# Graph recommender on eight cores: the rows' bit values computed by ScalarE in the prologue and kept in DRAM

## Chip, cores and metric

The kernel runs on the 8 NeuronCores of one Trainium2 chip. Every core runs the same program on its own 128 of the 1024 (user, item) pairs; there is no traffic between the cores. The metric is the device time in microseconds (us) of the slowest core.

## What is computed

A light graph convolution over 37,500 nodes (12,500 users, 25,000 items) and 375,000 edges (row, col, value), of which only the batch's scores are wanted. The reference, cut to what matters:

```python
all_emb = concatenate([user_emb, item_emb])            # 37500 x 64
acc = e = all_emb
for _ in range(3):                                     # three hops
    e = segment_sum(vals[:, None] * e[cols], rows)     # sparse matrix times e
    acc = acc + e
light_out = acc / 4
user_lm = 0.1 * (phi3 @ phi4) @ ulm_t + 0.9 * phi2 @ ulm_t
gamma_id = sum(light_out[users] * light_out[12500 + items], axis=1)
gamma_lm = sum(user_lm[users] * item_lm[items], axis=1)
return 0.5 * gamma_id + gamma_lm
```

## The kernel before

The kernel goes backwards from the batch. The nodes of the batch form a group of up to 64. The edges lie as 128 lanes of W = 2944 columns. For each of three levels it finds, among all edges, those whose row is in the set of nodes wanted, lists them by lane, and carries weights along them (a hop): level 0 finds the edges that end in the batch, level 1 those that end in the sources of these, level 2 the next ones. The number of groups is read from the data; in the profiled execution the loop over groups runs once.

**Prologue.** SyncE loads rows, cols and values (lines 404 to 409). ScalarE copies them into records, writes the rows' low seven bits (`row_low_digits`), their upper digits (`row_words`) and a packed copy of rows and columns to DRAM (lines 623 to 637), and then waits for the first list. VectorE makes the rows' 16-bit copy `word` (line 1059). SyncE writes zeros to the two tables of weights with 74 DMAs (line 433) and then asks for the first chunks of the next pass.

**The compares with the nodes (level 0).** For each pair of the group's nodes VectorE compares `word` with one node (line 1344, 128x2944) into one of two buffers `equal`, and TensorE adds each buffer into six PSUM banks (line 905, six matmuls). VectorE refills a buffer once TensorE has read it. GpSimd writes the descending numbers `keys` (an iota, line 596) ahead of the first gathers. Before the list is made VectorE waits for a handful of semaphores in one place (lines 1354 to 1357).

**Listing (levels 0 and 1).** VectorE picks the eight largest keys of each lane (lines 1114 to 1118), GpSimd gathers their records (line 525, eight indirect DMAs), VectorE enters them in the list (line 1124 onward) and picks the next eight in the meantime.

**A pass (levels 1 and 2).** A bitmap of the wanted nodes holds ten node-buckets of 128 in a word. A pass goes over 46 chunks of 8192 edges, four units of 2048 each. For a unit ScalarE (line 700), or for 18 of 48 units VectorE (lines 1069, 1070, 1072: three `tensor_scalar` over 128x1024 sixteen-bit elements), spreads the low digits into steps; TensorE looks the words up (line 822), VectorE masks them (line 1083, one a unit) and TensorE gathers each edge's own word (line 834). Behind chunk 3 of the first pass stands hop 0 (`carry_level`), in which VectorE, ScalarE, TensorE and GpSimd work in turn, GpSimd with indirect DMAs (lines 501 and 485).

**The bit of each edge.** A pass leaves for every edge the word of its row's bucket; the bit that counts is 2^((row // 128) mod 10). These values are made once in a group. GpSimd does it in `bits_of_rows` (lines 578 to 586), behind its part of hop 0, in seven operations over 128x2944, each of which waits for the one before: scale, add and subtract a large number (which rounds), scale, round, times -10, add, and shift into the exponent. ScalarE turns the result into sixteen-bit integers `bit_mask` at the end of the first pass (lines 755 to 757), and VectorE takes the semaphore `s_bits` before it does the AND with the words (lines 1330 to 1333). `bit_mask` is scratch space for the compaction of the last level, so a further group would need it anew; for that `raw_rows` is loaded again at the end of a group (line 449). SyncE, ScalarE, VectorE and GpSimd each take their own instructions strictly in the order of the code.

## Time and profile before

| | us |
|---|---|
| median of three runs | 1920.35 |
| lowest, highest | 1911.18, 1930.12 |
| the profiled execution | 1910.83 |
| its span on the slowest core (core 0) | 1909.1 |
| spans of cores 1 to 7 | 1841.0, 1863.1, 1815.6, 1729.7, 1835.1, 1806.7, 1898.5 |

The span reaches from the first to the last instruction of a core; 1.7 us of the execution lie around it. The time is that of the slowest core, so a change counts if it shortens core 0. The cores differ since their nodes have different numbers of edges. The order of the work on core 0 in us of the span: prologue and compares to 103, listing of level 0 to 157, first pass with hop 0 in it from 160 to 494, listing of level 1, second pass with hop 1 in it to about 951, and then the last level, a long series of gathers by GpSimd.

### The profile page before, as it was taken

To read this page: it belongs to the slowest core of one execution; us is meant where nothing else is said; L and a number is where in the kernel's file an instruction comes from. 1 tells how busy PE (TensorE), PEld (TensorE's weight loads), DVE (VectorE), ACT (ScalarE), POOL (GpSimd) and SP (SyncE) were. 2 spreads that over 40 slices of the span, in tenths; PEclk is the share of its full clock that TensorE was granted. 3 is DMA by queue.
4 is the path that set the end of the run, shared out by engine and by line. 5 is a ranking of instruction groups with operands and counts; after the bars stand their busy time and mean duration, and the time that the engine had idled before them with its cause. 6 is when DMAs were issued, how large, how long until landed. Compare 5 with 4: busy or idle time off the path is not lost. (4 is left out here: it accounts for less than half of the span.)

```text
span 1909.1 us, 17817 instructions; the slowest of 8 cores (1729.7 to 1909.1 us)
## 1 busy us (share of the span) xinstructions
PE 537.1 (28%) x4098; PEld 266.4 (14%) x4098; DVE 899.9 (47%) x1769; ACT 612.5 (32%) x794; POOL 907.3 (48%) x837
## 2 busy tenths in 40 slices
PE   1924205656212455664320010101101101111111
PEld 0301102222000222322120000001001000000001
DVE  5676299989895678685577079610000000000000
ACT  5005216989202687686300111111111111111111
POOL 0033591000362333344202688767667666767664
PEclk9965555555555555555555555555555555555555
DMA  7975206989301577675230100211111111111110
GB/s 251 348 203 115 35 28 203 279 247 270 111 1 29 156 226 215 203 221 125 64 86 8 23 18 17 71 23 24 22 22 26 23 22 23 25 21 26 21 23 16
DMA packets 110644, 184.71 MB, mean 97 GB/s; under 512 B 29357, under 2 KB 76717, under 8 KB 97645
## 3 DMA queue, kind: packets, MB, share of 16 engines
q1 hardware_dynamic: 79853, 157.05, 26.9%
q0 software_dynamic: 30288, 24.66, 8.6%
q10 hardware_dynamic: 432, 2.26, 0.3%
q14 instruction: 52, 0.43, 0.1%
q8 instruction: 19, 0.31, 0.1%
HBM read 155.70 MB, written 28.18 MB: 96 GB/s over the span
## 5 line engine op out<-in xcount | busy, mean ns | idle before, releaser
L700 ACT ACTIVATE work<-lists,step_bias 128x2048 f16<-128x2048 uint8 x230 | 439.0, 1989 | 133.7 <-ACTq L393 126.8
L535 POOL DMA_INDIRECT work<-emb,last_idx x296 | 297.5, 1005 | 246.4 <-POOLq L393 156.2
L537 POOL DMA_INDIRECT work<-weights,last_idx x296 | 299.5, 1012 | 90.2 <-issue 74.7
L1083 DVE SCALAR_TENSOR_TENSOR work<-work,digits,psum 128x512 f16<-128x512 uint8 x368 | 264.7, 739 | 135.4 <-DVEq L393 118.5
L842 PE MATMUL psum<-work 128*64 128x64 f32 x592 | 98.3, 321 | 812.9 <-issue 609.7
L684 ACT ACTIVATE work<-work,last_cvr 128x64 f32<-128x64 f32 x296 | 86.9, 340 | 715.7 <-ACTq L393 380.9
L822 PE MATMUL psum<-work,step_map 128*32 128x512 f16 x1472 | 226.4, 601 | 107.4 <-PEq L393 91.4
L1457 DVE TENSOR_TENSOR light<-light,psum 64x256 f32<-64x256 f32 x1 | 0.4, 414 | 536.8 <-DVEq L393 536.8
L525 POOL DMA_INDIRECT found<-edge_records,at_i x72 | 77.2, 1072 | 310.5 <-POOLq L393 291.3
L842 PEld LDWEIGHTS psum<-work 128*64 128x64 f32 x592 | 74.3, 216 | 837.1 <-issue 837.1
L501 POOL DMA_INDIRECT weights<-hop_work,dst x40 | 65.7, 1643 | 191.9 <-POOLq L393 144.2
L834 PE MATMUL psum<-select,work 128*128 128x4 f16 x1472 | 95.8, 170 | 210.5 <-PEq L393 203.2
L834 PEld LDWEIGHTS psum<-select,work 128*128 128x128 f16 x1472 | 69.0, 106 | 378.9 <-issue 378.9
L1070 DVE TENSOR_SCALAR work<-lists,lane_high 128x1024 f16<-128x1024 int16 x138 | 87.6, 635 | 0.9 <-issue 0.9
L1072 DVE TENSOR_SCALAR work<-work,lane 128x1024 f16<-128x1024 int16 x138 | 82.1, 595 | 0.0
L1069 DVE TENSOR_SCALAR work<-lists 128x1024 int16<-128x1024 int16 x138 | 76.3, 553 | 1.7 <-DVEq L393 1.4
L642 ACT ACTIVATE rcv<-lists 128x12 f32 (+1 forms) x14 | 2.8, 203 | 227.9 <-ACTq L393 227.9
L485 POOL DMA_INDIRECT hop_work<-emb,rc_i x56 | 57.4, 1024 | 19.5 <-issue 15.8
L822 PEld LDWEIGHTS psum<-work,step_map 128*32 128x32 f16 x1472 | 46.5, 101 | 125.5 <-issue 119.3
L1268 DVE TENSOR_REDUCE rounds_f<-psum 1x1 f32<-1x128 f32 x3 | 0.8, 279 | 130.1 <-DVEq L393 85.9
L483 POOL DMA_INDIRECT hop_work<-weights,rc_i x40 | 40.2, 1004 | 42.9 <-POOLq L393 31.0
L905 PE MATMUL psum<-hop_work,ident_h 128*128 128x512 f16 x228 | 53.6, 382 | 17.6 <-PEq L393 16.1
(265 smaller groups left out, 809.5 us busy)
## 6 DMA issues: line engine op xcount, KB each, us to landing
lists<-row_low_digits SPq DMA_DIRECT2D x92, 1024.0 KB
work<-row_words SPq DMA_DIRECT2D x368, 64.0 KB
weights<-zeros SPq DMA_DIRECT2D x72, 256.0 KB, 10.4
work<-emb,last_idx POOLq DMA_INDIRECT x296
work<-weights,last_idx POOLq DMA_INDIRECT x296
edge_records<-lists SPq DMA_DIRECT2D x1, 4416.0 KB, 16.1
lists<-rows SPq DMA_DIRECT2D x2, 1472.0 KB, 12.9
lists<-vals SPq DMA_DIRECT2D x2, 1472.0 KB, 20.3
```

The source lines that it names most:

```text
L525: pool.indirect_dma_start(found[:, b, j, :], None, recs_dram, bass.IndirectOffsetOnAxis(at_i[:, b, j:j + 1], 0)).then_inc(s_found[b], 16)
L535: pool.indirect_dma_start(last_source[:, t, j, :], None, emb, bass.IndirectOffsetOnAxis(last_col(t, j), 0)).then_inc(s_last_got[t], 16)
L537: pool.indirect_dma_start(last_weight[:, t, j, :], None, weights[1], bass.IndirectOffsetOnAxis(last_row(t, j), 0)).then_inc(s_last_got[t], 16)
L684: last = act.activation(last_scaled[:, t, j, :], last_source[:, t, j, :], ACT.Copy, scale=last_v(t, j))
L700: act.activation(steps[:, b, :].rearrange("p (a s k) -> p a s k", s=2, k=64), low[:, h, u * UNIT:(u + 1) * UNIT].rearrange("p (a k s) -> p ...
L822: last = pe.matmul(map_bank[i % MAP_BANKS][r * WORD_LANES:(r + 1) * WORD_LANES, :], step_map[:, :], spread[:, b, r * RUN:(r + 1) * RUN], s ...
L834: last = pe.matmul(word_bank[h % 2][:, at:at + RUNS], masked[:, i % 2, c * P:(c + 1) * P], select[:, 0 if i in VECTOR_UNITS else 1, :], st ...
L842: last = pe.matmul(out_sums, last_weight[:, t, j, :], last_scaled[:, t, j, :], start=False, stop=False, skip_group_check=True)
L1069: dve.tensor_scalar(even_digits[:, b, :], pairs, P - 1, None, ALU.bitwise_and).then_inc(s_even_digits, 1)
L1070: dve.tensor_scalar(apart[:, :, 1, :], pairs.rearrange("p (a k) -> p a k", k=64), lane_high[:, 0:1], 0.5, ALU.is_ge, ALU.subtract)
L1072: dve.tensor_scalar(apart[:, :, 0, :], even_digits[:, b, :].rearrange("p (a k) -> p a k", k=64), lane[:, 0:1], 0.5, ALU.is_ge, ALU.subtrac ...
L1083: dve.scalar_tensor_tensor(masked[:, i % 2, :], word_of[:, h, u * RUN:(u + 1) * RUN], digits[:, 0:1], map_bank[i % MAP_BANKS][:, :], ALU.i ...
```

## The change

The seven GpSimd operations behind hop 0 are gone. ScalarE computes the same values in its prologue, behind the DMA of the packed rows and ahead of its wait for the first list: nine activations (Copy with a scale and a bias) over 128x2944, of which the first seven wait each for the one before. Between the seventh and the eighth GpSimd does the one addition of two tensors. The rounding is done in two activations, as each adds one constant. The ninth writes `bit_mask`, and ScalarE sends it to a new DRAM tensor `row_bits` (128x2944, sixteen bits, 736 KB). `bucket` and `tens` lie in fields 2 and 3 of the tile `lists`. VectorE's `take` of `s_bits` at the end of the first pass is gone; in its place it waits for the landed DMA (`s_bits` at 17) before the listing of level 0. The reload at the end of a group fetches `row_bits` (736 KB) into `bit_mask` in place of the rows (1472 KB).

```diff
@@ SyncE, end of a group
                 take(sp, s_reload, 1)
+                sp.wait_ge(s_bits, 17)
                 sp.wait_ge(s_rows16, 17)
                 sp.dma_start(word[:, :], rows16_dram).then_inc(s_reloaded, 16)
-                sp.dma_start(raw_rows, rows).then_inc(s_reloaded, 16)
+                sp.dma_start(bit_mask[:, :], bits_dram).then_inc(s_reloaded, 16)
@@ GpSimd
-            def bits_of_rows():
-
-                step(pool.tensor_scalar(bucket, raw_rows, P / 2 - 0.25, 1.0 / P, ALU.subtract, ALU.mult))
-                whole(bucket)
-                step(pool.tensor_scalar(keys[:, :], bucket, BITS / 2 - 0.25, 1.0 / BITS, ALU.subtract, ALU.mult))
-                whole(keys[:, :])
-                step(pool.tensor_scalar(keys[:, :], keys[:, :], -float(BITS), None, ALU.mult))
-                step(pool.tensor_tensor(bucket, bucket, keys[:, :], ALU.add))
-                pool.tensor_scalar(bucket.bitcast(i32), bucket, 127.0, float(1 << 23), ALU.add, ALU.mult).then_inc(s_bucket, 1)
-
             landed(s_rows, 16 * 2, s_batch_here)
-            pool.wait_ge(s_rows_raw, 16)
+            pool.wait_ge(s_tens, 1)
+            pool.tensor_tensor(bucket, bucket, tens, ALU.add).then_inc(s_bucket, 1)
             pool.wait_ge(s_recs_dram, 16)
             pool.wait_ge(s_groups, 1)
...
                     add_level(level)
-                    if level == 0:
-                        bits_of_rows()
@@ ScalarE, prologue
             act.dma_start(packed_dram, field(1).bitcast(i32)).then_inc(s_packed, 16)
+            def step(ins):
+                ins.then_inc(s_bucket, 1)
+                take(act, s_bucket, 1)
+            def whole(x):
+                step(act.activation(x, x, ACT.Copy, bias=float(3 << 22)))
+                step(act.activation(x, x, ACT.Copy, bias=-float(3 << 22)))
+            step(act.activation(bucket, raw_rows, ACT.Copy, scale=1.0 / P, bias=0.25 / P - 0.5))
+            whole(bucket)
+            step(act.activation(tens, bucket, ACT.Copy, scale=1.0 / BITS, bias=0.25 / BITS - 0.5))
+            whole(tens)
+            act.activation(tens, tens, ACT.Copy, scale=-float(BITS)).then_inc(s_tens, 1)
+            take(act, s_bucket, 1)
+            step(act.activation(bucket.bitcast(i32), bucket, ACT.Copy, scale=float(1 << 23), bias=float(127 << 23)))
+            act.activation(bit_mask[:, :], bucket, ACT.Copy).then_inc(s_bits, 1)
+            act.wait_ge(s_bits, 1)
+            act.dma_start(bits_dram, bit_mask[:, :]).then_inc(s_bits, 16)
@@ ScalarE, end of the first pass
-                    if hop == 0:
-                        take(act, s_bucket, 1)
-                        act.activation(bit_mask[:, :], bucket, ACT.Copy).then_inc(s_bits, 1)
@@ VectorE, end of the first pass
-                if level == 1:
-                    take(dve, s_bits, 1)
@@ VectorE, before the listing of level 0
                             dve.wait_ge(s_packed, 18)
+                            dve.wait_ge(s_bits, 17)
                             dve.wait_ge(s_rows16, 17)
```

ScalarE in the prologue, from the packing of rows and columns to the loop over groups. Before:

```order
L634 ACTIVATE lists<-lists 128x2944
L635 ACTIVATE lists<-lists 128x2944
L637 DMA rows_and_sources<-lists 128x2944 [waits s_packed]
L735 TENSOR_LOAD groups_i [waits s_groups]
L735 ISA x2
L736 UNCONDITIONAL_BRANCH
```

In the changed kernel, from the same DMA on (`lists` holds all the fields; line 632 reads the rows, 634 starts the tens, 638 shifts into the exponent):

```order
L620 DMA rows_and_sources<-lists 128x2944 [waits s_packed]
L632 ACTIVATE lists<-lists 128x2944
L629 ACTIVATE lists<-lists 128x2944 [waits s_bucket]
L630 ACTIVATE lists<-lists 128x2944 [waits s_bucket]
L634 ACTIVATE lists<-lists 128x2944 [waits s_bucket]
L629 ACTIVATE lists<-lists 128x2944 [waits s_bucket]
L630 ACTIVATE lists<-lists 128x2944 [waits s_bucket]
L636 ACTIVATE lists<-lists 128x2944 [waits s_bucket]
L638 ACTIVATE lists<-lists 128x2944 [waits s_bucket]
L639 ACTIVATE bit_mask<-lists 128x2944 [waits s_bucket]
L641 DMA row_bits<-bit_mask 128x2944 [waits s_bits]
L739 TENSOR_LOAD groups_i [waits s_groups]
```

Nine activations and one DMA stand between the packed rows' DMA and the read of the number of groups.

GpSimd ahead of the loop over groups and at its start, in the changed kernel; before, the same rows stood there without the TENSOR_TENSOR, and the read of groups_i waited for s_rows_raw too:

```order
L569 DMA batch_rows<-emb,n_i 128x64
L479 ISA [waits s_rows]
L574 TENSOR_TENSOR lists<-lists 128x2944 [waits s_tens]
L577 TENSOR_LOAD groups_i [waits s_groups,s_recs_dram]
L577 ISA x2
L578 UNCONDITIONAL_BRANCH
L581 IOTA keys 128x2944
L528 DMA found<-edge_records,at_i 128x3 [waits s_at0]
```

The addition stands ahead of the iota that fills `keys`, which now comes behind it.

GpSimd behind hop 0, that is, during the first pass. Before:

```order
L516 COMPARE_AND_BRANCH
L476 ISA [waits s_got1]
L580 TENSOR_SCALAR lists<-lists 128x2944
L576 TENSOR_SCALAR lists<-lists 128x2944 [waits s_pool]
L582 TENSOR_SCALAR keys<-lists 128x2944 [waits s_pool]
L576 TENSOR_SCALAR keys<-keys 128x2944 [waits s_pool]
L584 TENSOR_SCALAR keys<-keys 128x2944 [waits s_pool]
L585 TENSOR_TENSOR lists<-lists,keys 128x2944 [waits s_pool]
L586 TENSOR_SCALAR lists<-lists 128x2944 [waits s_pool]
L596 IOTA keys 128x2944
L525 DMA found<-edge_records,at_i 128x3 [waits s_at0]
```

In the changed kernel:

```order
L519 COMPARE_AND_BRANCH
L479 ISA [waits s_got1]
L581 IOTA keys 128x2944
L528 DMA found<-edge_records,at_i 128x3 [waits s_at0]
L528 DMA found<-edge_records,at_i 128x3 x7
```

Of the eight operations over 128x2944 that stood between hop 0 and the gathers of level 1, the iota is left.

## Rows read from the trace of the kernel before

**Rows 1.** Spans by core: span and mean granted clock of TensorE.

```profile
core 0: 1909.1 us, clock 0.533
```

**Rows 2.** Windows, core 0: first all engines, then line 1083 alone (the masks).

```profile
234.00:305.00 71.00, 12.49 (x128) 4.86 (x128) 70.03 (x35) 10.89 (x6) 59.87 (x8) 0.50 0.18 57
...
234.00:305.00 71.00, 9.88 (x14) 0.50 0.18 57
305.00:376.00 71.00, 43.45 (x61) 0.50 0.94 278
```

**Rows 3.** Timeline of GpSimd behind hop 0: start us, us, engine, line, operation.

```profile
234.45 10.15 POOL L580 TENSOR_SCALAR lists<-lists 128x2944 f32<-128x2944 int32 x1 [4.16 <-DMA hop_work<-emb,rc_i]
244.79 10.12 POOL L576 TENSOR_SCALAR lists<-lists 128x2944 f32<-128x2944 f32 x1 [0.19 <-POOLq L393]
...
283.54 6.38 POOL L585 TENSOR_TENSOR lists<-lists,keys 128x2944 f32<-128x2944 f32 x1 [0.18 <-POOLq L393]
...
292.83 2.70 POOL L596 IOTA keys<- 128x2944 int32 x1
```

**Rows 4.** Timeline of VectorE in the same stretch and just behind it.

```profile
235.64 9.24 DVE L1069 TENSOR_SCALAR work<-lists 128x1024 int16<-128x1024 int16 x1
244.80 10.39 DVE L1070 TENSOR_SCALAR work<-lists,lane_high 128x1024 f16<-128x1024 int16 x1
...
266.73 9.08 DVE L1069 TENSOR_SCALAR work<-lists 128x1024 int16<-128x1024 int16 x1
275.73 7.91 DVE L1070 TENSOR_SCALAR work<-lists,lane_high 128x1024 f16<-128x1024 int16 x1
283.56 6.64 DVE L1072 TENSOR_SCALAR work<-work,lane 128x1024 f16<-128x1024 int16 x1
...
292.96 2.85 DVE L1070 TENSOR_SCALAR work<-lists,lane_high 128x1024 f16<-128x1024 int16 x1
...
298.23 0.41 DVE L1069 TENSOR_SCALAR work<-lists 128x1024 int16<-128x1024 int16 x1
298.56 0.47 DVE L1070 TENSOR_SCALAR work<-lists,lane_high 128x1024 f16<-128x1024 int16 x1
```

**Rows 5.** Timelines of ScalarE and VectorE at the end of the first pass.

```profile
488.91 2.64 ACT L757 ACTIVATE bit_mask<-lists 128x2944 int16<-128x2944 f32 x1
...
491.72 0.23 DVE L1088 CAST word<-psum 128x64 int16<-128x64 f32 x1 [0.69 <-DVEq L393]
```

**Rows 6.** Timeline of ScalarE in the prologue; ACTq is its DMA issue.

```profile
23.51 4.13 ACT L625 ACTIVATE lists<-lists 128x2944 f32<-128x2944 f32 x1 [4.24 <-DMA lists<-vals]
...
45.27 0.33 ACTq L637 DMA_DIRECT2D rows_and_sources<-lists  x1
```

**Rows 7.** Compares, line 1344 (ns min/median/max); VectorE behind them; GpSimd's iota.

```profile
L1344 DVE TENSOR_SCALAR hop_work<-word,ends x38: 980/986/1159, 48.0 to 101.7; 128x2944 f16<-128x2944 int16 x38
...
104.49 0.26 DVE L1358 TENSOR_SCALAR lists<-zeros,lane 128x72 f32<-128x72 f32 x1 [1.80 <-DVEq L393]
...
49.36 3.00 POOL L596 IOTA keys<- 128x2944 int32 x1 [26.34 <-issue]
```

**Rows 8.** TensorE: timeline of its first compares; a window behind the last one.

```profile
49.13 7.04 PE L905 MATMUL psum<-hop_work,ident_h 128*128 128x512 f16 x20 [16.14 <-PEq L393]
...
109.00:110.00 1.00, 0.00 (x0) 0.50 1.07 187
```

**Rows 9.** DMA issues: size, median us from issue to landing.

```profile
rows_and_sources<-lists ACTq DMA_DIRECT2D x1, 1472.0 KB, 11.2
```

**Rows 10.** Timelines of GpSimd and VectorE in the listing of level 0.

```profile
133.02 0.95 POOL L525 DMA_INDIRECT found<-edge_records,at_i  x1 [7.79 <-POOLq L393]
...
147.98 0.95 POOL L525 DMA_INDIRECT found<-edge_records,at_i  x1 [2.52 <-POOLq L393]
...
131.56 0.17 DVE L1124 CAST src_i<-found 128x8 int32<-128x8 f32 x1 [1.10 <-DVEq L393]
...
147.27 0.17 DVE L1124 CAST src_i<-found 128x8 int32<-128x8 f32 x1 [3.89 <-DVEq L393]
```

More of the change, by code:

```diff
@@ L84, in rec_kernel @@
     word_dram = nc.dram_tensor("row_words", (P * W,), u8, kind="Internal").ap()
+    bits_dram = nc.dram_tensor("row_bits", (P, W), i16, kind="Internal").ap()
     packed_dram = nc.dram_tensor("rows_and_sources", (P, W), i32, kind="Internal").ap()
@@ L141, in rec_kernel @@
         bucket = field(2)
+        tens = field(3)
         in_list = carver(lists[:, 6 * FIELD:9 * FIELD])
@@ L346, in rec_kernel @@
         s_bitmap, s_differ = sem("s_bitmap"), sem("s_differ")
-        s_pool, s_work_free, s_lm_here = sem("s_pool"), sem("s_work_free"), sem("s_lm_here")
+        s_tens, s_work_free, s_lm_here = sem("s_tens"), sem("s_work_free"), sem("s_lm_here")
         s_packed, s_reloaded = sem("s_packed"), sem("s_reloaded")
@@ L567, in _ @@
                                         bass.IndirectOffsetOnAxis(n_i[:, side:side + 1], 0)).then_inc(s_rows, 16)
-            def step(ins):
-                ins.then_inc(s_pool, 1)
-                take(pool, s_pool, 1)
-            def whole(x):
-                step(pool.tensor_scalar(x, x, float(3 << 22), float(3 << 22), ALU.add, ALU.subtract))
-            def bits_of_rows():
-                step(pool.tensor_scalar(bucket, raw_rows, P / 2 - 0.25, 1.0 / P, ALU.subtract, ALU.mult))
-                whole(bucket)
-                step(pool.tensor_scalar(keys[:, :], bucket, BITS / 2 - 0.25, 1.0 / BITS, ALU.subtract, ALU.mult))
-                whole(keys[:, :])
-                step(pool.tensor_scalar(keys[:, :], keys[:, :], -float(BITS), None, ALU.mult))
-                step(pool.tensor_tensor(bucket, bucket, keys[:, :], ALU.add))
-                pool.tensor_scalar(bucket.bitcast(i32), bucket, 127.0, float(1 << 23), ALU.add, ALU.mult).then_inc(s_bucket, 1)
             landed(s_rows, 16 * 2, s_batch_here)
-            pool.wait_ge(s_rows_raw, 16)
+            pool.wait_ge(s_tens, 1)
+            pool.tensor_tensor(bucket, bucket, tens, ALU.add).then_inc(s_bucket, 1)
             pool.wait_ge(s_recs_dram, 16)
```

## The prediction

> **What bounds the kernel now.** I read the spans by core first. The time is core 0's span of 1909.1 us [rows 1] and 1.7 us around it, 1910.8 in all. The chain that ended last says nothing here, since it stops at the last operations, so I went to where the change works: windows over the first pass, then the timelines of GpSimd, VectorE and ScalarE in it, and at last the prologue, which takes the work over.
>
> The windows hold the main reading. In the 71 us from 234 to 305 VectorE is busy for 70.03 us and yet makes only 14 masks; in the next 71 us it makes 61, one for each unit of the pass [rows 2]. Busy time alone would hide that. In the first of the two stretches the DMA engines idle (share 0.18), in the second they work at 0.94: everything else waits for VectorE. The timelines tell why. From 234.45 GpSimd runs the seven operations of the bit values [rows 3], and each spread operation of VectorE that starts beside one lasts until it ends: line 1070 starts at 244.80 and takes 10.39 us beside a GpSimd operation of 10.12 us from 244.79; line 1072 takes 6.64 us beside one of 6.38 us; with GpSimd quiet they take 0.41 and 0.47 us [rows 3, 4]. The masks between them (line 1083) keep their pace. So GpSimd's work looks hidden, as nobody waits for its result before 489, but its use of memory holds VectorE up, and VectorE sets the pass.
>
> That is also what the Trainium skill says in "SBUF — State Buffer", section "Who interferes with whom": VectorE and GpSimd share a pair of ports; a VectorE operation in a two-port mode, as `tensor_scalar` can be, and a GpSimd operation exclude each other for the length of a whole instruction. By that rule the removed stall is real, and the one addition that stays on GpSimd costs VectorE as well; the trace agrees in both directions.
>
> **The gain: GpSimd's seven operations behind hop 0.** Six spread operations are held. Their excess over 0.41 (line 1069) or 0.47 us (lines 1070, 1072) is 8.83 + 9.92 + 9.92 + 8.67 + 7.44 + 6.17 = 50.9 us (one of the 9.92 is line 1072, at 255.11, which repeats the row at 244.80) [rows 4]. A second way through the same stretch: 14 masks in place of 61 are 47 short, and 47/61 of 71 us is 54.7 us [rows 2]. It counts the iota's stall too. Bounds 50 and 54.7; I take 50.9. The iota of `keys` stays: it holds one spread operation for 2.85 - 0.47 = 2.4 us now [rows 3, 4], and will start at about 234.5, 1.2 us before the first spread operation, so it may hold about 1.5 us. I give that 0.9 us back to the producers, which refilled their buffers during the stall and won't be quite as far ahead. At the end of the pass nothing is won: `bit_mask` was ready at 491.55, before VectorE's last copy at 491.72 [rows 5]. What lies behind the pass waits for nothing but VectorE, so it all moves forward by the gain. All cores' spans have the stretch, so whichever is slowest gains it.
>
> **ScalarE's nine activations.** ScalarE is free from 45.6 us [rows 6] until the first list at about 159. The nearest rows over 128x2944 are 2.64 us (f32 to int16, contiguous) [rows 5] and 4.13 us (f32 written in steps of three) [rows 6]. These are contiguous, so 2.64 and some 0.15 us of waiting each: seven take 19.5 us, to 65. GpSimd's addition takes 6.4 us [rows 3], to about 72, with up to 1 us of wait for a compare to end. Two more activations end at 78, and the DMA is issued. Landing: 1472 KB took 11.2 us in the same crowded stretch [rows 9]; this is half the size, so at most 90. VectorE needs it at 104.5 [rows 7]. At the upper end, with 4.13 + 0.15 us for each of nine, 10.15 for the addition [rows 3] and 11.2 for landing, it is 45.6 + 38.5 + 10.2 + 11.5 = 105.8, and by then VectorE itself is late by more than that (next part). So the new wait costs 0. Its cover is the compares; were it gone, listing and everything behind it would wait for the DMA. The added bytes are in the same queues as the zeros and the first chunks; they push them by a few us, but the pass starts at 160.
>
> **GpSimd's addition and the iota beside the compares.** VectorE's 38 compares run from 48.0 to 101.7, one every 1.45 us, of which VectorE works 0.99 [rows 7]; TensorE sets that pace and is only two buffers behind. Four terms:
> - The addition holds the next compare for its 6.4 us; 0.46 us of that is VectorE's gap in each turn: 5.9 us. The trace of the iota at 49.36 shows that the port changes hands inside the loop: it takes 3.00 us there, 2.70 with VectorE held [rows 3, 7].
> - TensorE then idles for over 5 us. Its granted clock stands at 0.50 (1.2 GHz) in the window from 109, 5 us behind the last compare's matmuls [rows 8]. And it starts slowly: the first 20 matmuls take 7.04 us, where the loop's mean is 1.45/6 = 0.24 us each, so 4.8 us: 2.2 us for a slow start [rows 7, 8]. I expect a second one: 2.2 us. "TensorE: Matmul & The Clock Gate" in the Trainium skill, section "What's actually happening", has the same rule against this change, that idleness halves the clock until the engine has been kept busy again; by it the term is 2.2 us, without it 0.
> - The iota, today at 49.36, falls into TensorE's slow first turns and costs nothing. It now comes behind the addition, at about 74: 2.7 - 0.46 = 2.2 us, of which about half lies under the slow turns: 1.2 us.
> - Together the compares end 9.3 us later (bounds 3 and 15: the addition at half, or at 10.15 us with every term full).
>
> Not all of it reaches the first pass. The first gather of records today waits for the DMA engines, which are loading chunks: GpSimd is idle for 7.79 us before its second gather and only 2.52 us before the next; VectorE is idle for 1.10 and 3.89 us at the same points [rows 10]. A later start meets quiet engines. That swallows up to 5 us on either engine; I take 4.5, as GpSimd reads the number of rounds in its gap. So 9.3 - 4.5 = 4.8 us reach the pass (bounds 0 and 10.5).
>
> **The reload at a group's end** is half as large; the loop runs once, and its reload is asked for long before the end. 0 us.
>
> **Sum.** -50.9 + 4.8 = -46.1 us on the profiled execution: 1910.8 becomes 1864.7. This execution lies low among those shown: the median of three is 1920.35, which would become 1874.3. I give 1868, between the two.
>
> **Rivals.**
> - *The clock stays low.* If TensorE, once idle, runs the rest of the compares at 1.2 GHz: at about 73 some 21 compares are left, each at most 1.45 us longer, 30 us. The compares end 36 us late, 31.5 reach the pass: 1910.8 - 50.9 + 31.5 = 1891. For it: the clock did fall after the compares [rows 8]. Against it: the same loop got faster from its slow start.
> - *The addition doesn't get in.* If VectorE's compares keep the port among themselves, GpSimd adds at 102.7. The bits have landed at 102.7 + 6.4 + 5.6 + 0.3 + 11.2 = 126.2, 21.7 us after VectorE asks for them, and this is the one case in which the new wait ends last. About 17 reach the pass: 1877. Against it: the iota at 49.36 got in with 0.3 us lost [rows 7].
> - *The stall isn't GpSimd's (slower).* The spread operations of lines 1069 to 1072 might be slow behind hop 0 for a reason of their own, such as buffers still being filled. Then they stay as they are, the gain is 0 and the prologue still pays 4.8: 1915.6, and 1921 at the bound. The kernel is slower once more than 46 of the 50.9 us remain. Against it: six ends that fall together with ends of GpSimd's operations within 0.3 us, and DMA engines idle meanwhile.
> - *The gain is handed back in the pass.* Without the pause, chunks have to arrive at 0.94 of the DMA engines from 234 on. But from 305 on they did just that, with the same four full buffers at the start. It would be worth a few us: 1869 on the profiled execution.
>
> **Chances.** Forecast, with the last rival in it, 0.87; clock low 0.04; addition shut out 0.05; stall not GpSimd's 0.04. The range takes in the bounds (gain 50 to 54.7, cost 0 to 10.5, that is 1856 to 1871 from the profiled execution), the shift by up to 10 us for the median, and the two rivals on the near side: 1852 to 1892. A measurement of this kernel can tell about 1% from no change, some 19 us. Faster by more than that: 0.94, which leaves out the fourth case and some of the first; within it 0.04; slower 0.02.
>
> **What would show it.** In the profile after: no VectorE operation of lines 1069 to 1072's successors above 3 us; about 60 masks in the 71 us behind hop 0; the first pass about 51 us shorter from the end of hop 0 to its last copy. In the prologue: nine activations of about 2.65 us from 45.6; an addition of 6.4 us at about 65 with one compare of about 7 us beside it; a few slow matmuls behind it; the last compare at about 111; the bits landed by 90 and no wait for them; the first pass starting near 165. Wrong would be: long spread operations that remain, a listing that waits for `row_bits`, or compares that go on at half pace.

## The result, and the profile after

The kernel got faster. The changed kernel takes 1866.77 us (median of 4 runs, 1857.25 to 1868.53), the kernel before on the same chip 1925.23 us (1911.18 to 1936.08): a ratio of 0.969, 95% interval 0.9615 to 0.9765. A second measurement, below, gives 0.9745 (0.9701 to 0.9789). The forecast of 1868 us lies within 0.1% of the first median, the forecast ratio on the profiled executions, 1864.7 / 1910.8 = 0.976, inside both intervals. Part of that closeness is luck: the forecast started from figures in which the kernel before took 1910.8 and 1920.35 us. The medians differ by 58.5 us here and by 44.6 us in the second measurement, where 46.1 us was forecast. Some executions are a few per cent slower than the rest; the ratios leave them out, the medians and ranges take them in.

The slowest core is core 0 again, and its span is 43.2 us shorter than in [rows 1]:

```profile
core 0: 1865.9 us, clock 0.535
```

The windows of the masks (now line 1084) over 71 us from 239, just ahead of the first mask behind hop 0, and over the next 71, as in [rows 2] (length, busy and count, clock, DMA share, GB/s):

```profile
239.00:310.00 71.00, 42.82 (x60) 0.50 0.85 271
310.00:381.00 71.00, 39.71 (x57) 0.50 0.84 256
```

Where 14 masks stood there are 60, and the DMA engines work at 0.85 in place of 0.18. The two stretches now look alike: what was special about the first has gone.

The timelines of GpSimd and VectorE at the same place, against [rows 3, 4]:

```profile
239.10 2.58 POOL L581 IOTA keys<- 128x2944 int32 x1 [2.88 <-DMA hop_work<-emb,rc_i]
...
239.67 0.75 DVE L1084 SCALAR_TENSOR_TENSOR work<-work,digits,psum 128x512 f16<-128x512 uint8 x1 [26.09 <-DVEq L395]
240.33 1.63 DVE L1070 TENSOR_SCALAR work<-lists 128x1024 int16<-128x1024 int16 x1
...
241.88 0.47 DVE L1071 TENSOR_SCALAR work<-lists,lane_high 128x1024 f16<-128x1024 int16 x1
```

Nothing above 3 us is left among the spread operations. One is still held: line 1070 at 240.33 lasts until the iota ends (239.10 + 2.58 = 241.68), 1.2 us more than its usual 0.43. The page's costliest groups say the same of the whole run. In each row: busy us, mean ns, idle before.

```profile
L1071 DVE TENSOR_SCALAR work<-lists,lane_high 128x1024 f16<-128x1024 int16 x138 | 67.1, 486 | 0.0
L1073 DVE TENSOR_SCALAR work<-work,lane 128x1024 f16<-128x1024 int16 x138 | 66.1, 479 | 0.0
...
L1070 DVE TENSOR_SCALAR work<-lists 128x1024 int16<-128x1024 int16 x138 | 59.9, 434 | 3.0 <-DVEq L395 1.4
```

Before, the same three groups of 138 took 87.6, 82.1 and 76.3 us on the page. 246.0 less 193.1 is 52.9 us, and the count of instructions is the same: this is time in which an operation was held and yet was booked as busy.

The prologue, first ScalarE and its DMA (timeline; then the DMA issue with KB and us to landing):

```profile
46.69 2.66 ACT L632 ACTIVATE lists<-lists 128x2944 f32<-128x2944 int32 x1 [0.40 <-ACT lists L618]
...
73.27 2.66 ACT L638 ACTIVATE lists<-lists 128x2944 int32<-128x2944 f32 x1 [7.25 <-ACTq L395]
76.05 2.66 ACT L639 ACTIVATE bit_mask<-lists 128x2944 int16<-128x2944 f32 x1
78.74 0.35 ACTq L641 DMA_DIRECT2D row_bits<-bit_mask  x1
```

```profile
row_bits<-bit_mask ACTq DMA_DIRECT2D x1, 736.0 KB, 8.1
```

The bits have landed at about 78.74 + 8.1 = 86.9 us. VectorE needs them for its first operation of the listing, which is at 111.87 (below). Then GpSimd, VectorE and TensorE around the addition (timelines; the row with x38 is the group of all the compares, now line 1342, with ns min/median/max):

```profile
66.11 7.04 POOL L574 TENSOR_TENSOR lists<-lists 128x2944 f32<-128x2944 f32 x1 [43.11 <-ACT lists L636]
73.10 3.31 POOL L581 IOTA keys<- 128x2944 int32 x1
...
65.92 0.99 DVE L1342 TENSOR_SCALAR hop_work<-word,ends 128x2944 f16<-128x2944 int16 x1 [0.36 <-DVEq L395]
67.35 10.73 DVE L1342 TENSOR_SCALAR hop_work<-word,ends 128x2944 f16<-128x2944 int16 x3 [0.45 <-DVEq L395]
...
49.15 19.30 PE L906 MATMUL psum<-hop_work,ident_h 128*128 128x512 f16 x78 [16.16 <-PEq L395]
...
74.08 2.61 PE L906 MATMUL psum<-hop_work,ident_h 128*128 128x512 f16 x6 [5.62 <-PEq L395]
77.34 34.20 PE L906 MATMUL psum<-hop_work,ident_h 128*128 128x512 f16 x144 [0.66 <-PEq L395]
```

```profile
L1342 DVE TENSOR_SCALAR hop_work<-word,ends x38: 968/986/6577, 48.0 to 109.0; 128x2944 f16<-128x2944 int16 x38
```

The chain reads straight down. GpSimd starts the addition at 66.11, beside a compare that ends at 66.91, and ends it at 73.15. The compare behind it, from 67.35, takes 6.58 us in place of 0.99: it ends 0.8 us behind the addition, so nearly all of its work was done after it. The iota, from 73.10 to 76.41, holds the next compare in the same way. TensorE runs out of compares and idles for 5.62 us. Its next six matmuls take 2.61 us, where six take 1.45 in the steady loop. The last compare starts at 109.0, 7.3 us later than in [rows 7].

TensorE's granted clock in windows of 2 us (length; PE, PEld, DVE, ACT, POOL busy and count; clock; DMA share; GB/s):

```profile
70.00:72.00 2.00, 0.00 (x0) 0.00 (x0) 2.00 (x1) 0.00 (x0) 2.00 (x1) 1.00 1.06 347
72.00:74.00 2.00, 0.00 (x0) 0.00 (x0) 2.00 (x2) 0.73 (x1) 2.00 (x2) 0.63 1.07 340
74.00:76.00 2.00, 1.92 (x5) 0.73 (x6) 2.00 (x1) 1.93 (x1) 2.00 (x1) 0.50 1.06 336
...
80.00:82.00 2.00, 1.86 (x10) 0.74 (x9) 1.74 (x2) 0.00 (x0) 0.00 (x0) 1.00 1.06 341
```

While TensorE idled the clock fell from 1.00 (2.4 GHz) to 0.50 (1.2 GHz), and at 80 it was back at 1.00 with the loop running. "TensorE: Matmul & The Clock Gate" in the Trainium skill, section "What's actually happening", says that idleness brings the lower clock and work the higher one: the trace agrees.

Last, the listing of level 0 and the two ends of the first pass, against [rows 5, 7, 10]. In the kernel before, the pass began with this row:

```profile
160.07 0.43 DVE L1069 TENSOR_SCALAR work<-lists 128x1024 int16<-128x1024 int16 x1 [0.72 <-DVEq L393]
```

In the changed kernel:

```profile
111.87 0.26 DVE L1357 TENSOR_SCALAR lists<-zeros,lane 128x72 f32<-128x72 f32 x1 [1.87 <-DVEq L395]
...
138.16 0.17 DVE L1125 CAST src_i<-found 128x8 int32<-128x8 f32 x1 [0.26 <-DVEq L395]
152.64 0.17 DVE L1125 CAST src_i<-found 128x8 int32<-128x8 f32 x1 [2.46 <-DVEq L395]
164.94 0.43 DVE L1070 TENSOR_SCALAR work<-lists 128x1024 int16<-128x1024 int16 x1 [0.72 <-DVEq L395]
...
441.15 0.22 DVE L1089 CAST word<-psum 128x64 int16<-128x64 f32 x1 [0.70 <-DVEq L395]
...
138.97 0.94 POOL L528 DMA_INDIRECT found<-edge_records,at_i  x1 [6.29 <-POOLq L395]
...
153.35 0.94 POOL L528 DMA_INDIRECT found<-edge_records,at_i  x1 [2.35 <-POOLq L395]
```

The listing starts 7.4 us later (111.87, was 104.49) and the first pass 4.8 us later (164.94, was 160.1), because the waits for gathers at these two points shrank: GpSimd's from 7.79 to 6.29 us, VectorE's from 1.10 and 3.89 to 0.26 and 2.46. The 4.8 us are of this one execution. When the changed kernel was profiled again, the second of VectorE's waits was gone as well:

```profile
150.53 0.17 DVE L1125 CAST src_i<-found 128x8 int32<-128x8 f32 x1 [0.26 <-DVEq L395]
```

and the pass began at 163.1, only 3.0 us later than before.

### The profile page after: what moved, and what is told of

It is laid out like the page before. It is cut to its first block and busy times, and to the rows that moved or that the text cites. A ratio compares the mean times of both kernels' runs of the same rounds, so it can differ in the third digit from the quotient of the medians.

```text
span 1865.9 us, 17822 instructions; the slowest of 8 cores (1686.9 to 1865.9 us)
## 1 busy us (share of the span) xinstructions
PE 534.8 (29%) x4098; PEld 264.2 (14%) x4098; DVE 853.1 (46%) x1769; ACT 633.5 (34%) x802; POOL 856.9 (46%) x831
## 5 line engine op out<-in xcount | busy, mean ns | idle before, releaser
L1071 DVE TENSOR_SCALAR work<-lists,lane_high 128x1024 f16<-128x1024 int16 x138 | 67.1, 486 | 0.0
L1073 DVE TENSOR_SCALAR work<-work,lane 128x1024 f16<-128x1024 int16 x138 | 66.1, 479 | 0.0
L1070 DVE TENSOR_SCALAR work<-lists 128x1024 int16<-128x1024 int16 x138 | 59.9, 434 | 3.0 <-DVEq L395 1.4
```

The costliest lines, as they stand in the source:

```text
L1071: dve.tensor_scalar(apart[:, :, 1, :], pairs.rearrange("p (a k) -> p a k", k=64), lane_high[:, 0:1], 0.5, ALU.is_ge, ALU.subtract)
L1073: dve.tensor_scalar(apart[:, :, 0, :], even_digits[:, b, :].rearrange("p (a k) -> p a k", k=64), lane[:, 0:1], 0.5, ALU.is_ge, ALU.subtrac ...
```

## The experiments

All but one start from the changed kernel; only the lines shown differ. None leaves out a part of the computation; several do a part twice. Since single times move by 1 to 2%, I read most of them by a few figures from the profile, on core 0 and as the mean over the eight cores: the last compare, the first spread operation of the first pass (line 1070), VectorE's AND behind the last copy of that pass, the time between the two, and the length of the last level, from the AND of the second pass to VectorE's closing product of the two embeddings, 8 us before the end. In us:

| | last compare | first spread | end of pass 1 | pass 1 alone | last level, core 0 |
|---|---|---|---|---|---|
| before | 101.7 (99.2) | 160.1 (156.9) | 492.2 (491.3) | 332.1 (334.4) | 949.4 |
| changed | 109.0 (107.7) | 164.9 (163.7) | 441.5 (446.4) | 276.6 (282.8) | 957.0 |
| changed, again | 109.2 (107.4) | 163.1 (163.4) | 438.3 (446.8) | 275.2 (283.4) | 965.0 |
| seven back | 110.5 (107.5) | 164.2 (163.3) | 492.2 (496.3) | 328.0 (333.0) | 955.6 |
| seven in halves | 108.6 (108.0) | 162.5 (163.7) | 490.3 (494.2) | 327.8 (330.4) | 952.1 |
| seven in eighths | 109.4 (107.5) | 163.2 (163.3) | 452.2 (454.8) | 289.0 (291.5) | 969.7 |
| addition twice | 115.4 (113.5) | 169.2 (167.4) | 456.7 (451.4) | 287.5 (283.9) | 949.9 |
| addition in eighths | 105.6 (103.1) | 162.8 (160.9) | 441.4 (443.9) | 278.6 (283.0) | 964.4 |
| iota first | 107.8 (106.7) | 162.1 (163.0) | 435.7 (446.6) | 273.6 (283.6) | 953.8 |
| bits late | 105.6 (102.0) | 184.9 (175.7) | 461.4 (459.1) | 276.5 (283.4) | 983.6 |
| bits late, again | 109.5 (103.2) | 172.2 (172.7) | 448.2 (456.0) | 276.0 (283.3) | 950.3 |
| VectorE adds | 100.5 (99.2) | 158.5 (157.0) | 441.3 (441.2) | 282.8 (284.2) | 953.3 |

(Means over the cores in brackets.) The verdicts rest on the four columns up to the pass alone, and there on the means above all. Where the pass isn't edited its mean stays at 282.8 to 283.9 us, while core 0's moves between 273.6 and 278.6 and is once 287.5 (addition twice). In the five executions whose prologue is that of the changed kernel the mean of the last compare is 107.4 to 108.0 and core 0's 108.6 to 110.5. Every row is one profiled execution, that of the kernel before too. The last level, on which none of these edits bears, moves by 20 us on core 0 by itself, so that a difference below some 10 us at the end of the pass can't be followed to the end of one run.

**The seven operations back on GpSimd, their result unused.** The question is whether GpSimd's work as such holds VectorE, or the wait for its result, or the buffers.

```
-            pool.wait_ge(s_tens, 1)
+            take(pool, s_tens, 1)
...
+            def seven():
+                step(pool.tensor_scalar(keys[:, :], raw_rows, P / 2 - 0.25, 1.0 / P, ALU.subtract, ALU.mult))
+                for _ in range(3):
+                    step(pool.tensor_scalar(keys[:, :], keys[:, :], float(3 << 22), float(3 << 22), ALU.add, ALU.subtract))
+                step(pool.tensor_scalar(keys[:, :], keys[:, :], -float(BITS), None, ALU.mult))
+                step(pool.tensor_tensor(keys[:, :], keys[:, :], keys[:, :], ALU.add))
+                step(pool.tensor_scalar(keys_i, keys[:, :], 127.0, float(1 << 23), ALU.add, ALU.mult))
...
                     add_level(level)
+                    if level == 0:
+                        seven()
```

> The changed kernel with seven GpSimd operations of the old sizes and kinds put back behind hop 0; they work on the scratch tile keys and nobody uses or waits for their result. Theory (GpSimd's operations hold VectorE's spread operations): the seven take 57 us again, six spread operations take 6 to 10 us each, the first pass ends some 55 us later (last copy at about 496 in place of 441 on core 0), and the time is that of the kernel before plus the prologue's 5 us, 1915 to 1930. Rival (the old stall came from the wait for the bits or from buffers being filled behind hop 0): nobody waits for these seven, so the pass ends at 441 and the time stays near 1867.

It took 1916.9 us (1913.76 to 1948.36, 10 runs), the kernel before beside it 1923.29: ratio 0.9992 (0.9942 to 1.0041). The whole gain is gone. The pass is 51.4 us longer than in the changed kernel (mean +50.2). GpSimd and VectorE, timeline of core 0:

```profile
245.33 10.12 POOL L581 TENSOR_SCALAR keys<-keys 128x2944 f32<-128x2944 f32 x1 [0.20 <-POOLq L395]
...
245.34 10.39 DVE L1087 TENSOR_SCALAR work<-lists,lane_high 128x1024 f16<-128x1024 int16 x1
```

Start and end fall together as in [rows 3, 4] (the end within 0.3 us), though nobody waits for these results and `bit_mask` is long in DRAM. The rival that the spread operations are slow behind hop 0 for a reason of their own has fallen.

**The seven in eighths.** Does GpSimd's total time count, or the size of one instruction?

```
+                for n in range(7):
+                    for at in range(0, W, W // 8):
+                        here = slice(at, at + W // 8)
...
+                            step(pool.tensor_scalar(x, x, float(3 << 22), float(3 << 22), ALU.add, ALU.subtract))
```

> As the kernel with the seven operations put back, but each cut into 8 pieces of 128x368, 56 operations in all. Theory (the hold lasts for a whole instruction and changes hands between instructions): no spread operation is held for longer than one piece, about 1.3 us, the masks go on beside the pieces, and the pass loses 25 to 45 us in place of 55. Rival (what counts is GpSimd's total work, however cut): 55 us or more are lost, as the pieces' total is not smaller.

1894.62 us (one run). The pass is 12.4 us longer than in the changed kernel (mean +8.7), not 25 to 45: I missed this by far. GpSimd works for longer than the whole instructions did: from 238 to 316, where the kernel before took from 234.5 to 292.8, and it is busy for 67.4 us there in place of 57.2. So the total grew while the loss fell to a quarter. Most of the pieces take 1.4 to 1.6 us (timelines):

```profile
239.67 1.51 POOL L584 TENSOR_SCALAR keys<-lists 128x368 f32<-128x368 int32 x1 [0.19 <-POOLq L395]
...
239.68 0.76 DVE L1095 TENSOR_SCALAR work<-lists,lane_high 128x1024 f16<-128x1024 int16 x1
240.36 0.47 DVE L1097 TENSOR_SCALAR work<-work,lane 128x1024 f16<-128x1024 int16 x1
```

The spread operation of 239.68 starts with the piece of 239.67 and ends 0.74 us before it does, 0.3 us late. The next one starts while the same piece runs and isn't late at all. So at 368 columns a GpSimd instruction does not hold VectorE to its end. "SBUF — State Buffer" in the Trainium skill, "Who interferes with whom", has whoever comes first block the other for the whole instruction. The trace bears that out for instructions of 2944 columns, and for those of 1472 below, but not for these; the measurement decides.

**The seven in halves.** The same loop, with `W // 2`.

> The seven operations put back behind hop 0, each cut into 2 pieces of 128x1472. In eighths they cost the pass 12 us, whole 51. Theory (a hold of a whole instruction, with the port free in between): a spread operation is held for up to one piece, 5 us, and the pass loses 40 to 50 us. Rival (only the reading and writing phases hold, which grow in proportion): 12 to 15 us are lost, as with eighths.

1912.28 us (one run; before beside it 1914.22). The pass is 51.2 us longer than in the changed kernel (mean +47.6). Timelines:

```profile
244.27 5.17 POOL L584 TENSOR_SCALAR keys<-lists 128x1472 f32<-128x1472 int32 x1 [0.20 <-POOLq L395]
...
244.28 5.43 DVE L1095 TENSOR_SCALAR work<-lists,lane_high 128x1024 f16<-128x1024 int16 x1
...
297.29 1.42 POOL L592 TENSOR_SCALAR keys<-keys 128x1472 int32<-128x1472 f32 x1 [0.19 <-POOLq L395]
...
297.34 1.65 DVE L1095 TENSOR_SCALAR work<-lists,lane_high 128x1024 f16<-128x1024 int16 x1
```

A half holds for its whole length. The last two rows tell width from time: this half is no longer than a piece of 368 columns (1.42 us beside 1.51), and yet the spread operation beside it ends behind it, 1.65 us long in place of 0.47. So what counts here is the number of columns and not how long the instruction takes. Somewhere between 1472 and 368 columns this changes. By what rule, the runs don't tell.

**The addition twice.** What does the one addition that stayed cost?

```
-            pool.wait_ge(s_tens, 1)
+            take(pool, s_tens, 1)
+            pool.tensor_tensor(keys[:, :], bucket, tens, ALU.add).then_inc(s_tens, 1)
+            take(pool, s_tens, 1)
             pool.tensor_tensor(bucket, bucket, tens, ALU.add).then_inc(s_bucket, 1)
```

> The changed kernel with the addition in the prologue made twice, the first time into the scratch tile keys. Theory: a second addition of 7 us holds a compare for its whole length, with TensorE idle beside it; the last compare starts 6 to 7.5 us later than 109.0 (115 to 116.5), and since the slack in the listing's gathers is used up by now, 6 to 7 us of it reach the start of the first pass (first spread operation at 171 to 172 in place of 164.9). Rival (the compares' delay came from the clock and the iota, the addition itself being cheap): less than 3 us.

1874.25 us (one run). Timelines and the group of the compares:

```profile
65.25 6.55 POOL L574 TENSOR_TENSOR keys<-lists 128x2944 f32<-128x2944 f32 x1 [42.49 <-POOLq L395]
71.99 6.85 POOL L576 TENSOR_TENSOR lists<-lists 128x2944 f32<-128x2944 f32 x1 [0.18 <-POOLq L395]
...
65.82 17.95 DVE L1344 TENSOR_SCALAR hop_work<-word,ends 128x2944 f16<-128x2944 int16 x4 [0.26 <-DVEq L395]
```

```profile
L1344 DVE TENSOR_SCALAR hop_work<-word,ends x38: 968/986/7104, 47.7 to 115.4; 128x2944 f16<-128x2944 int16 x38
```

The last compare is 6.4 us later (mean +5.8): the second addition holds a second compare, and its length goes into the compares almost whole. The first spread operation is only 4.3 us later (mean +3.7), where I expected 6 to 7. The waits for the gathers still had something to give: GpSimd's, 6.29 us in the changed kernel, is 3.14 us here.

**The bits late.** Does the new wait cost anything once its cover is gone?

```
+            for _ in range(12):
+                step(act.activation(tens, raw_rows, ACT.Copy))
             step(act.activation(bucket, raw_rows, ACT.Copy, scale=1.0 / P, bias=0.25 / P - 0.5))
```

> The changed kernel with 12 more activations over 128x2944 ahead of ScalarE's nine, so the chain starts 12 x 2.78 = 33.4 us later. Theory (the new wait of VectorE is covered by about 24 us: bits landed at 86.9, wanted at 111.5): the addition then runs from about 99.5, beside the last compares, the bits land at about 120 and VectorE's first operation of the listing starts at about 120 in place of 111.9; that is 8 us, nearly all of which reaches the first pass (first spread operation near 173). Rival (the wait isn't covered by the compares at all and already ends last): the whole 33 us are added.

1924.78 us (one run), far more than expected. The place is right: the first operation of the listing waits for the DMA and starts at 121.33. But cores 0 and 1 both start their first pass at 184.9 and core 0's last level takes 983.6 us, while core 5 starts at 173.1. Core 1 was as late as core 0 and the others show no such excess, so I took it for a disturbance of that execution and ran the same kernel again:

> The kernel with 12 more activations once more. In its first run cores 2 to 7 were up to 10 us late, as the theory had it, but cores 0 and 1 lost 20 and 24 us by the start of the first pass, with VectorE pausing for 1 to 3 us between operations that wait for nothing, and another 27 and 30 us in the last level. Theory (a disturbance of that pair of cores, not of the kernel): this time cores 0 and 1 start the first pass at about 173 and 171, and the time is 1870 to 1885. Rival (the late chain itself causes it): the same pauses on the same cores and 1920 or more again.

1869.43 us (one run). The timelines of VectorE and GpSimd:

```profile
121.30 0.26 DVE L1359 TENSOR_SCALAR lists<-zeros,lane 128x72 f32<-128x72 f32 x1 [10.78 <-DMA row_bits<-bit_mask]
...
99.19 6.38 POOL L574 TENSOR_TENSOR lists<-lists 128x2944 f32<-128x2944 f32 x1 [75.78 <-ACT lists L638]
```

With the addition 33.1 us later, and the bits with it, the listing stands at 121.3 (+9.4; mean +11.1) and the pass begins at 172.2 (+7.3; mean +9.0). The wait costs what sticks out, and nothing as it is. The excess of the first run didn't come back, so it isn't this kernel's as such. Its cause is unknown.

**The changed kernel again**, without an edit.

> The changed kernel itself once more, beside the others of this call. Theory: the ratio to the kernel before lies at 0.970 to 0.977 (50.7 us of 1909 are 0.973), the first pass of core 0 ends within 2 us of 441.5; what is more or less than that lies in the last level, whose length on core 0 moves by some 8 us from run to run with no change to it.

1869.65 us (1862.74 to 1872.5, 5 runs), before 1914.22 (1909.54 to 1930.66, 11 runs): ratio 0.9745 (0.9701 to 0.9789). Core 0's first pass ends at 438.3, a little outside the 2 us around 441.5 that I had expected; the mean over the cores is that of its first profile within 0.4 us.

**VectorE adds.** A version without the addition on GpSimd, the copy in DRAM or the wait in the listing; the edit is against the kernel before. The values take two other fields, so that they don't lie where the prologue's data do.

```
-        bucket = field(2)
+        bucket = field(5)
+        tens = field(3)
@@ GpSimd: bits_of_rows() and its call removed
@@ ScalarE, start of the group loop: six activations
+                tens_of_rows()
@@ ScalarE, behind its carry of hop 0: exponent and copy into bit_mask
+                            bits_of_rows()
@@ VectorE
                             carry_level(0, 0)
+                            take(dve, s_tens, 1)
+                            dve.scalar_tensor_tensor(bucket, tens, -float(BITS), bucket, ALU.mult, ALU.add).then_inc(s_bucket, 1)
```

> A third placing of the same work: ScalarE makes bucket and tens in six activations beside the compares, VectorE makes bucket - 10 x tens in one operation over 128x2944 directly behind its part of hop 0, where it waits for 26 us anyway, and ScalarE's last two activations follow its own part of hop 0. No GpSimd operation, no copy in DRAM, no wait in front of the listing. Theory (the prologue's price is GpSimd's addition and the iota behind it): the last compare starts at about 102 in place of 109, the first pass at about 160 in place of 165, the end of the pass at about 436.5 in place of 441.5 on core 0; time 0.2 to 0.3% under the changed kernel. Rival (the price is ScalarE's work or the fuller queues): compares end at 109 as in the changed kernel.

1865.18 us (1863.42 to 1898.87, 6 runs): ratio 0.9752 (0.9698 to 0.9806), next to 0.9745 of the changed kernel. The group of the compares and the timelines of VectorE and ScalarE:

```profile
L1349 DVE TENSOR_SCALAR hop_work<-word,ends x38: 980/986/1159, 47.3 to 100.5; 128x2944 f16<-128x2944 int16 x38
```

```profile
206.29 3.23 DVE L1324 SCALAR_TENSOR_TENSOR lists<-lists 128x2944 f32<-128x2944 f32 x1 [0.26 <-DVEq L394]
...
236.26 0.75 DVE L1086 SCALAR_TENSOR_TENSOR work<-work,digits,psum 128x512 f16<-128x512 uint8 x1 [24.16 <-DVEq L394]
...
209.65 2.66 ACT L639 ACTIVATE lists<-lists 128x2944 int32<-128x2944 f32 x1 [3.81 <-ACTq L394]
```

Multiply and add are one operation of 3.23 us on VectorE, ahead of a wait of 24.16 us that is there anyway (26.09 in the changed kernel). The compares end where they did before (mean 99.2 both times), with six of ScalarE's activations beside them: their delay in the changed kernel is not the price of ScalarE's work. Over the eight cores the first pass ends 5.2 to 5.6 us earlier than in the changed kernel. On core 0, which sets the time, it ends at 441.3 and not at the 436.5 that I expected: the start is 6.4 us earlier, but the pass alone took 282.8 in place of 276.6 us, where the mean grew by 1.4 only. The times can't tell the two kernels apart.

**The addition in eighths.** If short GpSimd instructions hold less, the addition should get cheaper too.

```
-            pool.tensor_tensor(bucket, bucket, tens, ALU.add).then_inc(s_bucket, 1)
+            for at in range(0, W, W // 8):
+                part = slice(at, at + W // 8)
+                pool.tensor_tensor(bucket[:, part], bucket[:, part], tens[:, part], ALU.add).then_inc(s_bucket, 1)
...
-            take(act, s_bucket, 1)
+            take(act, s_bucket, 8)
```

> The changed kernel with GpSimd's addition cut into 8 pieces of 128x368. Theory, as the run with the seven operations in pieces suggests (short instructions hold VectorE for 0.2 to 0.3 us each): no compare takes longer than 2 us beside the addition, TensorE doesn't idle, its clock stays at 1.00, and the last compare starts at 104 to 105 in place of 109.0. Rival (each piece is held in full): the same 7 us are lost and the last compare starts at 109.

1874.63 us (one run). Timelines, then TensorE's window (busy, clock, DMA share, GB/s):

```profile
65.31 12.19 POOL L576 TENSOR_TENSOR lists<-lists 128x368 f32<-128x368 f32 x8 [42.40 <-ACT lists L638]
...
68.85 1.41 DVE L1344 TENSOR_SCALAR hop_work<-word,ends 128x2944 f16<-128x2944 int16 x1 [0.19 <-DVEq L395]
```

```profile
72.00:74.00 2.00, 1.79 (x8) 1.00 1.06 347
```

Eight pieces take 12.19 us in place of 7.04, a compare beside them 1.41 in place of 0.99 us. The compares keep coming, one every 1.6 us, TensorE pauses for no more than 0.28 us between two of them and its clock stays at 1.00. The last compare is at 105.6: 3.4 us earlier than in the changed kernel (mean 4.6), though not at the 104 to 105 expected. The iota behind the pieces is still whole and holds a compare, and TensorE idles for 1.87 us there. Both costs of the addition, the long hold and the clock, went together.

**The iota first.** The iota of `keys` put back to where it stood, ahead of the addition.

```
+            pool.iota(keys_i, pattern=[[-1, W]], base=W, channel_multiplier=0).then_inc(s_keys, 1)
             pool.wait_ge(s_tens, 1)
...
-                    pool.iota(keys_i, pattern=[[-1, W]], base=W, channel_multiplier=0).then_inc(s_keys, 1)
+                    if level:
+                        pool.iota(keys_i, pattern=[[-1, W]], base=W, channel_multiplier=0).then_inc(s_keys, 1)
```

> The changed kernel with GpSimd's iota of level 0 ahead of its wait for the tens and of the addition, where nothing keeps it from running at about 24 us (written for the one group that this input has). Theory: of the 7.3 us that the compares end later, the iota's part is 2 to 3.5 us, as it follows the addition at once and takes 3.3 us beside a held compare; the last compare then starts at 105.5 to 107. Rival (the iota lies under TensorE's slow restart and costs nothing, as I half assumed): 108.5 to 109.

1859.21 us (one run; before beside it 1907.87). The group of the compares:

```profile
L1344 DVE TENSOR_SCALAR hop_work<-word,ends x38: 973/986/6774, 47.7 to 107.8; 128x2944 f16<-128x2944 int16 x38
```

The compares end 1.2 us earlier (mean 1.0), not 2 to 3.5. So about half of the iota's 2.4 us of hold lies under TensorE's slow restart, as the prediction had it; I had raised the term after reading the profile, wrongly. On core 0 one microsecond is within the scatter; the mean, 106.7 beside 107.4 to 108.0, carries the reading.

## Why the prediction was right, and where it wasn't

- **The bound and the stall.** Right, and shown: taking GpSimd's operations away shortened the pass, putting them back with nobody waiting for them lengthened it by 51.4 us (mean 50.2).
- **The gain, 50.9 us (bounds 50 and 54.7).** From the first held operation to the last copy of the pass it was 491.72 - 235.64 = 256.1 us [rows 4, 5] and is 441.15 - 240.33 = 200.8: 55.3 us on core 0, just over the upper bound. The mean over the cores of the pass is 51.6 us. The 50.9 was the sum of six holds. The iota's hold fell from 2.4 to 1.2 as well, a microsecond that I gave to the producers and that they didn't take, and I had left out a small seventh hold: line 1069 at 292.23 took 0.81 us, 0.4 more than usual. Together that is 52.5 us, and the spread operations of the whole run account for 52.9 us. The other 2.4 of core 0 are within what its pass moves by from one execution to the next.
- **ScalarE.** As worked out: activations of 2.66 us, a start at 46.69 (I said 45.6), the DMA issued at 78.74, landed at about 86.9.
- **The new wait, 0.** Right. It has some 24 us of cover, and costs when that is gone: with the bits 33.1 us late the listing was 9.4 us late.
- **The compares' end, 9.3 us later.** Too high, by a little: 7.3 us (mean 8.5), and 6.9 to 8.8 over the five executions with this prologue (means 8.2 to 8.8). The hold is 6.58 - 0.99 - 0.46 = 5.1 us (I took 5.9, the whole addition less the gap; but it had begun ahead of the held compare). The slow restart is 2.61 - 1.45 = 1.2 us (I took 2.2, from the slow first matmuls at 49.13 [rows 8], of which there were 20; here there are six). The iota is 1.0 to 1.2 us (1.2).
- **4.5 us absorbed in the listing.** The mechanism is there: the waits for the gathers shrank and gave part of the delay back. The size depends on the execution and on the core. In the profiled execution it was 7.3 - 4.8 = 2.5 us, as GpSimd's 7.79 us only fell to 6.29 and VectorE kept one wait of 2.46 us. In the four other executions with this prologue core 0 took up 4.5 to 4.7 us. In the mean over the cores it was only 1.7 to 2.0 us: core 7 had no such wait before either (0.26 us at both points). So the step that was mis-sized is this one for the cores as a whole, by more than 2 us; for core 0 it was about right.
- **4.8 us reach the pass.** In the profiled execution this came out exact, by luck: two terms that were each 2.0 us too high cancelled. In the other four executions it was 2.4 to 4.1 us on core 0, and in the mean over the cores 6.4 to 6.8 us.
- **The sum, -46.1 us.** The end of the first pass came forward by 50.7 us on core 0 (mean 44.9), and that of the second by 50.8 (951.4 to 900.6), the span by 43.2. The 7.6 us between are in the last level, 949.4 to 957.0, which over all these runs but the first with late bits (983.6) lies between 949.4 and 969.7 with nothing changed in it. That is scatter and no effect that I could name.
- **The rivals.** The clock fell, as the first rival feared, but came back within the loop. The addition got in between two compares. The stall was GpSimd's. Nothing was handed back in the pass: 60 and 57 masks in the two stretches, with the DMA engines at 0.85 and 0.84.

## What to carry to other kernels

An engine whose result nobody waits for can still be on the path: look for instructions that are much longer than their group's median and end together with one of another engine, and count units of work per stretch, not busy time. Work moved off GpSimd pays where it ran beside the engine that sets the pace; before moving it, try cutting it into narrow instructions, which in the one run that tried it won back 39 of 51 us on core 0 (mean 41.5 of 50.2) without any move, though GpSimd itself took 20 us longer. Where an operation can't go elsewhere, look for a long wait of the engine that sets the pace and put it ahead of that, as VectorE's addition ahead of its wait in hop 0.

## What the runs showed of the hardware that was not expected

- How long GpSimd holds a spread operation of VectorE depends on its instruction's width, and neither on its total nor on the time of one: 128x2944 holds to the end (10.12 and 10.39 us), 128x1472 too (5.17 and 5.43 us, and also where the half takes 1.42 us), 128x368 not (1.51 us, held for 0.3). In eighths GpSimd's seven operations took 67.4 us of work in place of 57.2, over 78 in place of 58 us, and still cost the pass a quarter of what the whole ones did.
- In the compares the two engines get on side by side at that width: 1.41 in place of 0.99 us for a compare, 12.19 in place of 7.04 us for the addition.
- A pause of 5.62 us in TensorE's work brought the lower clock (0.50), and the cost was 1.2 us in all: six matmuls at about half pace (2.61 in place of 1.45 us).
